# The fold's sums: x added on TensorE and copied back by ScalarE, instead of added by VectorE

## What was changed

TensorE makes six more matmuls at the end of each channel's sum. Four fp16 ones (two constants, two banks) subtract the offset, and two fp32 ones multiply x's rows by the identity, all in the same accumulation. ScalarE copies the two banks over x's rows, ahead of the item in which VectorE would have added them, and VectorE's `onto_x` is gone.

```diff
+LESS = (4624.0, 5780.0)
+assert P * sum(LESS) == OFFSET
...
+        less = sb("less", [P, len(LESS), P], F16)
+        ones = sb("ones", [P, HB], F16)
...
+            pool.memset(ones[:, :], 1.0)
+            for n, value in enumerate(LESS):
+                pool.memset(less[:, n, :], -value)
...
-                def chunk(t):
+                def summed(t, c):
+
+                    act.wait_ge(s_pe, t * ITEMS + (ITEMS * NCH * L + CRED_PE + K * (c + 1)))
+                    rows = act_a[:, bass.ds(t * CW + c * FA, CW)].rearrange("p (h e) -> p h e", h=2)
+                    act.activation(rows, banks[:, 2 * c:2 * c + 2, 0:HB], ACT.Copy).then_inc(s_xadd, 1)
+
+                def chunk(t, first_chunk):
                     for m in range(ITEMS):
+                        c, rest = divmod(m - LAG - 4, K)
+                        if rest == 0 and (c >= 0 or not first_chunk):
+                            summed(t if c >= 0 else t - 1, c % CG)
...
-                with act.Fori(0, NCH) as t:
-                    chunk(t)
+                chunk(0, True)
+                with act.Fori(1, NCH) as t:
+                    chunk(t, False)
+                summed(NCH - 1, CG - 2)
+                summed(NCH - 1, CG - 1)
...
-                def onto_x(t, c):
-                    dve.wait_ge(s_pe, t * ITEMS + (ITEMS * NCH * L + CRED_PE + K * (c + 1)))
-                    rows = act_a[:, :].rearrange("p (c e) -> p c e", c=CG)[:, c, bass.ds(t * CW, CW)]\
-                        .rearrange("p (h e) -> p h e", h=2)
-
-                    dve.scalar_tensor_tensor(out=rows, in0=banks[:, 2 * c:2 * c + 2, 0:HB], scalar=-OFFSET, in1=rows,
-                                             op0=ALU.add, op1=ALU.add).then_inc(s_xadd, 1)
-
                 def finish(t, m, first):
...
-                    c, rest = divmod(m - LAG - 4, K)
-                    if rest == 0 and (c >= 0 or not first):
-                        onto_x(t if c >= 0 else t - 1, c % CG)
...
-                onto_x(NCH - 1, CG - 2)
-                onto_x(NCH - 1, CG - 1)
...
                                     ins = pe.matmul(banks[:, 2 * c + h, 0:HB], lhs[:, :], part.bitcast(F16)[:, at:at + HB],
                                                     start=(K * ki + k == 0 and lhs is by_half),
-                                                    stop=(K * ki + k == KK - 1 and lhs is by_128))
+                                                    stop=False)
+                        if ki == K - 1:
+                            for n in range(len(LESS)):
+                                for h in range(2):
+                                    pe.matmul(banks[:, 2 * c + h, 0:HB], less[:, n, :], ones[:, :], start=False, stop=False)
+                            for h in range(2):
+                                rows = act_a[:, bass.ds(t * CW + c * FA + h * HB, HB)]
+                                ins = pe.matmul(banks[:, 2 * c + h, 0:HB], ident[:, :], rows, start=False, stop=True)
                         ins.then_inc(s_pe, 1)
```

## The computation

```python
slices = [feature[:, :, ki:ki + Hm, kj:kj + Wm] for ki in range(K) for kj in range(K)]   # K = 3
...
term = jnp.floor(motif * motif_nn * c_max[..., None, None] / Cg)
out_ser = motif * batch_mask + term
...
for k in range(K * K):
    ki, kj = (k // K, k % K)
    out = out.at[:, :, :, ki:ki + Hm, kj:kj + Wm].add(ser2[:, :, :, k])
...
x = x + _L0_conv_ref(_gn(x), ...)
x = x + _L1_conv_ref(_gn(x))
x = x + _L2_conv_ref(_gn(x), ...)
x = x + _L3_conv_ref(_gn(x))
```

## The kernel as it stood

| | |
|---|---|
| median of 3 runs | 1435.97 us (1434.29 to 1437.74) |
| profiled execution, its own time | 1435.94 us |
| its span, granted TensorE clock | 1434.1 us, 0.782 |
| VectorE busy | 1218.5 us (85%) |
| ScalarE busy | 760.6 us (53%) |
| TensorE matmuls busy | 614.6 us (43%) |
| VectorE line 1036, additions onto x | 56 times, median 854 ns |
| ScalarE idle ahead of line 714, until a product | 94.7 us over 168 |
| TensorE granted clock, 470 to 515 us (first fold) | 0.96 |
| TensorE granted clock, 1166 to 1208 us (second fold) | 0.84 |

### Its profile

One profiled execution on the slowest core, in us unless ns is written; L12 is line 12 of the kernel. 1 busy time (PEld: TensorE's weight loads), 2 busy tenths in 40 slices (PEclk: granted clock), 3 DMA queues, 4 the chain that ended last, 5 costly groups with the idle time before them and its releaser, 6 DMA issues.

```text
span 1434.1 us, 10438 instructions
## 1 busy us (share of the span) xinstructions
PE 614.6 (43%) x2646; PEld 322.5 (22%) x2646; DVE 1218.5 (85%) x1434; ACT 760.6 (53%) x549; POOL 445.2 (31%) x475
## 2 busy tenths in 40 slices
PE   0675069000035565655207740780000376656654
PEld 0332034000013333333103320340000233323332
DVE  5888199999889999999348871999998899989995
ACT  0441065222269989898203511642222788878984
POOL 2554032000045445454005531220000544434550
PEclk9997579555569999999658975895555688998998
DMA  7049800100143332322580597001101433362354
GB/s 277 0 51 118 101 0 0 67 25 42 67 144 93 105 98 87 111 83 77 97 169 0 65 115 89 0 0 67 59 8 76 142 95 96 98 191 91 98 128 115
DMA packets 17478, 120.01 MB, mean 84 GB/s; under 512 B 4784, under 2 KB 5040, under 8 KB 14640
## 3 DMA queue, kind: packets, MB, share of 16 engines
q1 hardware_dynamic: 7376, 67.71, 22.4%
q0 software_dynamic: 10080, 52.08, 11.8%
HBM read 61.97 MB, written 28.70 MB: 63 GB/s over the span
## 4 chain that ended last, share of the span: by engine, by line
DVE 55%; PE 13%; issue 12%; DMA 11%; SPq 3%; POOL 2%; ACT 2%; DVEq 1%; ACTq 0%; POOLq 0%
DVE work L931 23%; DVE work L355 11%; PE banks L1104 7%; DMA act_a<-shared 6%; PE banks L1161 6%; SPq L436 3%; DVE shared L918 3%; DVE act_a L1036 3%; DMA work<-factors,where 3%; DVE work L1024 3%; DVE work L1028 2%; DVE shared L883 2%; POOL work L555 2%; DVE work L1027 2%; DVE act_a L813 1%
## 5 line engine op out<-in xcount | busy, mean ns | idle before, releaser
L555 POOL DMA_INDIRECT work<-factors,where x126 | 252.9, 2007 | 610.7 <-DVE where L1012 349.1
L355 DVE SCALAR_TENSOR_TENSOR work<-work,weight,shared 128x2016 f32<-128x2016 f32 (+2 forms) x252 | 399.9, 1616 | 34.8 <-POOL work L568 23.6
L714 ACT ACTIVATE work<-work 128x2016 int16<-128x2016 f32 x168 | 314.9, 1875 | 94.7 <-DVE work L355 94.7
L931 DVE CUSTOM_DVE_ANT_1 work<-shared 128x4418 uint8<-128x4418 f32 (+2 forms) x68 | 323.2, 4813 | 0.1
L1161 PE MATMUL banks<-work,by_half 128*128 128x336 f16 x1008 | 193.8, 334 | 280.9 <-DVE work L1024 156.7
L718 ACT ACTIVATE work<-work 128x2016 f16<-128x2016 int8 x112 | 210.9, 1883 | 3.6
L1161 PE MATMUL banks<-work,by 128*128 128x336 f16 x1008 | 189.6, 329 | 0.0
L1161 PEld LDWEIGHTS banks<-work,by_half 128*128 128x128 f16 x1008 | 93.0, 104 | 375.6 <-DVE work L1024 190.4
L688 ACT ACTIVATE work<-shared 128x4704 int8<-128x4704 f32 x8 | 33.0, 4123 | 226.5 <-DVE stat L931 226.5
L765 DVE BATCH_NORM_STATS2 work<-shared x256 | 100.1, 459 | 35.5 <-DMA shared<-act_a 29.2
L1161 PEld LDWEIGHTS banks<-work,by 128*128 128x128 f16 x1008 | 105.9, 105 | 56.9
(11 more groups left out here) (141 smaller groups left out, 854.0 us busy)
## 6 DMA issues: line engine op xcount, KB each, us to landing
act_a<-shared SPq DMA_DIRECT2D x32, 588.0 KB, 26.1
factors<-shared SPq DMA_DIRECT2D x8, 2352.0 KB, 7.0
shared<-in_x_dram SPq DMA_DIRECT2D x2, 4608.0 KB, 18.3
shared<-act_a SPq DMA_DIRECT2D x16, 576.0 KB, 10.7
out_dram<-act_a SPq DMA_DIRECT2D x3, 2016.0 KB, 12.1
work<-factors,where POOLq DMA_INDIRECT x126, 4.8
out_dram<-act_a SPq DMA_DIRECT2D x1, 1824.0 KB, 20.9
out_dram<-act_a SPq DMA_DIRECT2D x1, 672.0 KB, 5.1
```

Source lines behind the costliest of these rows:

```text
L355: eng.scalar_tensor_tensor(out=pt[:, m % NBUF, k0:k1 + 1, :], in0=wins, scalar=weight[:, j:j + 1], in1=f, op0=ALU.mult, op1=ALU.mult).then ...
L555: pool.indirect_dma_start(nb[:, n % NSLOT, at:at + size], None, kept[L].rearrange("p (e o) -> (p e) o", o=1), IndirectOffsetOnAxis(where[: ...
L714: act.activation(first.bitcast(I16), pt[:, m % NBUF].rearrange("p k e -> p (k e)"), ACT.Copy, bias=-0.5, scale=2.0).then_inc(s_q, 1)
L931: dve.tensor_tensor_reduce(out=spare[:, n % 2, 0:rows, 0:width], in0=fa[:, ca, ra:ra + rows, wa:wa + width], in1=fa[:, cb, rb:rb + rows, w ...
```

## Expected

VectorE was taken to set the fold's pace, tied to TensorE by four product buffers. Channels +11 us, fold ends +3 and the clock 0 net gave 1449 us, range 1434 to 1478.

## Measured

New time over old: 1.0015, so close to no change.

The changed kernel took 1436.73 us (median of 20 runs, 1434.96 to 1438.78) and the kernel before 1435.09 us (median of 20, 1431.71 to 1437.74). The ratio is 1.0015 with a 95% interval of 1.0008 to 1.0022: slower by 1.6 us, inside 0.2%.

A forecast was written before the change was run, and what follows sets the result against it.

The forecast's parts named there:

- VectorE saves 0.77 us per channel: In the folds, taking the 0.87 us addition onto x off VectorE saves 0.77 us to the next start.
- the added matmuls cost 1.74 us behind a channel's last bytes: TensorE, channel's last item: four more fp16 matmuls cost 0.6 us, two fp32 ones 1.14, together 1.74 us.
- VectorE waits about 1.0 us for the longer sum: Slack covers 0.75 of 1.74 us; VectorE waits 1.0, saves 0.77: net +0.2 us per channel, 56 times, +11 us.
- the clock was put at 0 net: Added matmuls exposed 1.7 to 3.5 us at 1.2 GHz, against fewer 0.4 us second-layer waits: 0 net, risk mostly upwards.
- the fold ends: The two ends of the folds get 1.7 us each, +3 us.
- strongest case named for the other side: Denser TensorE holds full clock, second fold's waits vanish, VectorE's wait stays under 0.6 us: 1426 us; faster had chance 0.15.
- ScalarE slack for the copy: The copy put on ScalarE takes some 0.7 us, where ScalarE was said to have slack.

## Afterwards

### Why the prediction was wrong

**The outcome.** The change made the kernel 1.6 us slower (1436.73 beside 1435.09 us, ratio 1.0015, interval 1.0008 to 1.0022) where 14 us slower was forecast, 1449 us in a range of 1434 to 1478. The time lies in the range, 2.7 us above its lower end, but the size was wrong, and the outcome is the one within 0.2% that had been given a chance of 0.12 against 0.73 for slower. The time stays where it was because two amounts of about 12 us cancel. A longer wait of VectorE for TensorE costs +0.23 us in each of some 52 channel steps, +12.1 us, and TensorE's clock, which with the added matmuls stays at 2.4 GHz in nearly all of these steps, gives back 11.7 us. Both amounts are read from the steps of the two traces.

**Right: VectorE saves 0.77 us per channel.** With the six added matmuls moved out of the way and ScalarE's copy cut to 16 elements, the step of a channel was 9.25 us where it was 10.02, which is 40 us over 52 steps. The kernel then took 1391.5 beside 1433.35 us. That these 42 us lie close to 56 x 0.77 = 43 is chance in part: in the traces the steps also lost the 11.8 us that the lower clock had added, and longer fold ends, longer stalls and new waits for fetched neighbours took about 8 us of them back.

**Right: the added matmuls cost 1.74 us behind a channel's last bytes.** The trace has 1.7 us: the channel's last item took 3.58 us on TensorE, 1.88 before. For the two fp32 ones 1.14 us was worked out; their records cover 1.29 us, and the next item's matmuls started 1.13 us after them. The Trainium skill, FP8 and Floating Point Precision, section "TensorE Precision Notes", has true fp32 as four passes through the array; the trace agrees: the kernel before starts an fp32 matmul of 460 columns every 0.78 us, and that is four periods of 2.4 GHz a column.

**Right: VectorE waits about 1.0 us for the longer sum and, with 0.77 us saved, is 0.2 us slower per channel.** It waited 0.90 us in the mean (21.7 us in 24 waits), and the step at full clock went from 10.02 to 10.25 us. That it is the place and not the amount of TensorE's work was shown by moving four of the six matmuls into TensorE's gap ahead of the wait for the last bytes: 0.33 us of wait, a step of 9.68 us and 1413.7 us in all, with more TensorE work in the same stretch (186.3 us of 250 instead of 175.3). With all six there it was 1410.0 us.

**Wrong: the clock was put at 0 net, with the risk upwards.** The forecast let the added 1.7 us fall on channels at the lower clock, 3.5 us each, and set that against the waits that a busier TensorE would lose. In the changed kernel the granted clock was 1.00 over 430 to 680 us and over 1140 to 1260 us, where it had been 0.97 and 0.89. The steps that the lower clock had lengthened in the kernel before hold 4.1 us in the first fold and 7.7 us in the second; in the changed kernel 0.1 us is left. So no channel of these stretches paid 3.5 us, and 11.7 us came back. In the changed kernel's second fold the lower clock is left behind its two long pauses, where output is stored: the clock granted over 1270 to 1280 us was 0.66, and a channel step there took 11.10 us instead of 10.25, which is counted with the stalls below. A test of this alone kept VectorE's additions and put twelve idle matmuls of 176 columns into TensorE's gap: the products' waits for TensorE went from 4.3 to 0.7 us in the first fold and from 6.8 to 0.9 us in the second. Its time fell by 1.8 us only (1431.55 beside 1433.35), since VectorE met 3.0 us of waits for the fetched neighbours in the first fold (0.5 before), the fold ends grew by 2.6 us, and the first fold started later. So what the clock gives is shown in the channel steps, and not in the time of a whole kernel. In the changed kernel, where VectorE still pauses for 0.9 us per channel, the first fold has 0.5 us of the waits for neighbours; that its pauses spare it the others is an argument and not shown. Of the strongest case named for the other side, 1426 us, the full clock came about, and the wait under 0.6 us that it also supposed did not: it was 0.90.

**Not foreseen: the second fold's fetches.** The steps with output stores in flight, whose products wait for neighbours that GpSimd fetches, stalled for 12.7 us in the kernel before and for 9.2 us after. That is 3.5 us, from one trace of each. With the idle matmuls in the gap it was 12.2 us, with four of the six matmuls moved 13.5, so neither the higher clock nor the added matmuls shorten it in those traces; it stays open whether it belongs to the change.

**The sum in the two traces.** Steps +12.1, clock -11.7, stalls -3.5, the last channels of the folds +1.5 (6.47 for 5.73 us, twice): -1.6 us, beside -1.7 measured between the marks (273.03 - 270.27 + 282.07 - 286.51). From the last mark to the last rows in place the folds took 5.44 and 5.45 us instead of 4.43 and 4.03, which is +2.4 us (there TensorE works off its last items, then the six matmuls and the copy). With the +1.5 of the last channels the fold ends cost 3.9 us where 3 were forecast. The spans of the two traces differ by 0.3 us, the medians by 1.6, so the sum explains the traces and is no finer than 1 or 2 us for the medians.

**Too little weight: ScalarE.** The forecast gave ScalarE slack for the copy. It has it in the changed kernel, where ScalarE still idles 8.8 us of 250 (21.8 before). But with all added matmuls off the path the step stopped at 9.77 us, with ScalarE busy for 248.4 of 250 us, and only the short copy brought it to 9.25. ScalarE takes 9.77 us a channel with four matmuls moved too, so it hides what the last two could give: the six ahead of the wait brought about 25 us (from 1.6 us above the kernel before to 23.4 below it), the four alone 21 of them, and ScalarE's copy holds back another 18.5 (1409.99 to 1391.53).

### What to carry to other kernels

Work moved to an engine with idle time is free only where that idle time lies. TensorE had over 2 us of it ahead of a channel's last item and 1.07 us behind it, of which 0.75 us passed before the next product would wait; the part of the sum that does not need the last bytes belongs ahead of the wait for them, which was worth 21 us here for four small matmuls (from 1.6 us above the kernel before to 19.7 below it). Before a lower clock is reckoned into a forecast as a risk, ask what the added work does to the pause behind which it was seen: added matmuls may pay for themselves in part. And when an addition leaves the pacing engine, add up the busy time of the next one as well, as here ScalarE with its copy needed 9.77 us a channel and VectorE 9.25.

### What the runs showed of the hardware

In the kernel before the clock fell with pauses of TensorE of at most 2.43 us, one in each channel's 10 us, over 430 to 680 and 1140 to 1260 us. Sometimes TensorE came back to the item behind the pause with six matmuls in 1.86 us instead of 1.03, and a product waited for them:

```profile
500.92 1.86 PE L1161 MATMUL banks<-work,by_half 128*128 128x336 f16 x6 [2.30 <-DVE work L1028]
502.57 1.76 PE L1161 MATMUL banks<-work,by 128*128 128x336 f16 x6
504.17 1.02 PE L1161 MATMUL banks<-work,by_half 128*128 128x336 f16 x6
504.48 1.62 DVE L355 SCALAR_TENSOR_TENSOR work<-work,weight,shared 128x1344 f32<-128x1344 f32 x1 [0.66 <-PE banks L1161]
```

With twelve small matmuls in that pause (about 1.07 us) the granted clock went from 0.97 to 0.99 and in the second fold's stretch from 0.89 to 0.99. The Trainium skill, TensorE: Matmul & The Clock Gate, section "What's actually happening", says that a monitor of how busy the engine has been sets the clock to one of two levels, 1.2 and 2.4 GHz; the traces agree, as they hold these two levels alone, and less of the lower one where the pause was filled.

GpSimd's issue of a fetch took longer in the kernels in which VectorE hardly waits. The mean over 430 to 680 us was 2.10 us in the kernel before, 2.23 us with the idle matmuls in the gap and 2.15 us with all six matmuls moved and the short copy; there VectorE waited for 2.5 to 3.7 us of the fold's part of this stretch. It was 1.92 us in the changed kernel, 1.89 us with four matmuls moved and 1.74 us with six, where VectorE waited for 21.7, 11.0 and 9.8 us. Within each of the two groups the means do not follow the waits. Before, then changed:

```profile
L555 POOL DMA_INDIRECT work<-factors,where x55 | 115.7, 2103 | 121.7 <-DVE work L355 121.7
```

```profile
L562 POOL DMA_INDIRECT work<-factors,where x55 | 105.6, 1919 | 130.2 <-DVE work L359 130.2
```

The cause was not tested. The Trainium skill, GPSIMD Engine Reference, section "1. Specifications", says that GpSimd shares its SBUF interfaces with VectorE and contends with instructions that read two SBUF inputs, as the products do. The difference between the two groups agrees with it, and no run here sets it apart from other causes.
